# A mixture-of-experts tile loop: TensorE reads a tile's expert number once, one step early, and keeps it for the W2 products

## The edit

`expert(t)` is called once for each tile: for tile 0 ahead of the loop, and for tile t+3 in step t, between `hidden(t+2)` and `hidden_transposes(t+1)`. The register is kept in a dictionary, used by `hidden` one step later and by `down` three steps later, and then given up.

```
@@ def hidden(t):
                 p = t % 2
-                e = expert(t)
+                e = experts[t]
@@ def down(t):
                 p = t % 2
-                e = expert(t)
+                e = experts.pop(t)
@@ the loop
+            experts[0] = expert(0)
             for t in range(-3, STEPS):
                 if t + 3 < STEPS:
                     tile_transposes(t + 3)
                 if 0 <= t + 2 < STEPS:
                     hidden(t + 2)
+                if 0 < t + 3 < STEPS:
+                    experts[t + 3] = expert(t + 3)
                 if 0 <= t + 1 < STEPS:
                     hidden_transposes(t + 1)
                 if 0 <= t:
                     down(t)
```

More of the change, by code:

```diff
@@ L1124, in expert @@
                 return bass.ds(pe.value_load(tab[0:1, t:t + 1], min_val=0, max_val=NE - 1), 1)
+            experts = {}
             def hidden(t):
                 p = t % 2
-                e = expert(t)
+                e = experts[t]
                 pe.wait_ge(s_tc, t + 1)
```

## The program it belongs to

```
g = t @ gate_w.T + gate_b                     # 16 experts
top_vals, top_idx = jax.lax.top_k(g, 4)       # 4 of them for each token
route_w = softmax(top_vals)
h = t_flat @ mlp1_w[e].T + mlp1_b[e]          # 192 -> 768, for each expert e
a = min(x_glu, 7) * sigmoid(1.702 * x_glu) * (clip(x_lin, -7, 7) + 1)     # 384
y = a @ mlp2_w[e].T + mlp2_b[e]               # 384 -> 192
out = x + sum over e of comb[n, e] * y
```

## Baseline

| | |
|---|---|
| median of 3 runs | 607.11 us (600.91 to 621.76) |
| the profiled execution's own time | 600.92 us |
| its span in the profile | 599.0 us |
| TensorE products busy | 426.2 us, 71% |
| TensorE weight loads busy | 282.2 us, 47% |
| VectorE | 328.3 us, 55% |
| GpSimd | 301.8 us, 50% |
| ScalarE | 245.1 us, 41% |

### Profiler output for the unedited kernel

The page is one execution under the profiler, slowest core; times in us unless marked ns, Lnnn a source line. Parts: engine busy times, 40 slices in busy tenths (PEclk is TensorE's granted clock), DMA queues, the critical chain, the costliest instruction groups (busy, mean ns, idle before and its releaser), DMA issues.

```text
span 599.0 us, 10513 instructions
## 1 busy us (share of the span) xinstructions
PE 426.2 (71%) x2889; PEld 282.2 (47%) x2889; DVE 328.3 (55%) x836; ACT 245.1 (41%) x570; POOL 301.8 (50%) x362
## 2 busy tenths in 40 slices
PE   0017659498989733896888888888888888888840
PEld 0005118165666422453455555555555555555530
DVE  0577784464665438873355555555555555555530
ACT  0765533243544211100445555554444554554420
POOL 7788600004223420001377777677777777777640
PEclk9999999697988955555799999999999999999995
DMA  8887537200000000011133333333333333333335
GB/s 229 243 210 188 156 89 199 89 2 15 13 22 20 14 15 19 22 49 46 38 56 56 57 58 60 56 61 59 56 57 56 57 59 59 59 58 61 49 34 105
DMA packets 36430, 42.65 MB, mean 71 GB/s; under 512 B 8730, under 2 KB 27692, under 8 KB 36380
## 3 DMA queue, kind: packets, MB, share of 16 engines
q0 software_dynamic: 16976, 18.94, 20.4%
q1 hardware_dynamic: 17694, 22.25, 13.3%
q10 hardware_dynamic: 1710, 0.80, 0.5%
HBM read 27.48 MB, written 14.49 MB: 70 GB/s over the span
## 4 chain that ended last, share of the span: by engine, by line
PE 56%; DVE 19%; issue 11%; DMA 4%; ACT 4%; POOL 2%; SPq 1%; DVEq 0%; ACTq 0%; POOLq 0%
PE pair L1157 7%; PE pair L1135 7%; PE pair L1139 4%; PE pair L1137 4%; PE pair L1136 4%; PE pair L1138 4%; DMA WQK<-in_m 3%; DVE R L693 3%; DVE R L698 3%; PE pair L1146 3%; PE pair L1099 3%; PE pair L1098 2%; PE pair L1120 2%; DVE W1s L396 1%; PE pair L1032 1%
## 5 line engine op out<-in xcount | busy, mean ns | idle before, releaser
L693 DVE TENSOR_SCALAR R<-pair 128x384 f32<-128x384 f32 x79 | 44.1, 558 | 124.2 <-PE pair L1139 124.2
L358 POOL DMA_INDIRECT R<-t_dram,Li x79 | 77.8, 984 | 24.3 <-issue 23.8
L367 POOL DMA_INDIRECT out<-R,Li x40 | 66.9, 1673 | 39.3 <-ACT R L861 25.2
L849 ACT ACTIVATE R<-pair 128x384 f32<-128x384 f32 x79 | 38.7, 490 | 116.5 <-PE pair L1139 116.5
L1135 PE MATMUL pair<-W1s,R 128*128 x158 | 52.8, 334 | 41.5 <-DVE R L698 26.3
L367 POOL DMA_INDIRECT acc_odd<-R,Li x39 | 64.8, 1662 | 26.9 <-ACT R L861 20.5
L1157 PE MATMUL pair<-W2s,R 128*128 x711 | 73.4, 247 | 1.3 <-ACT R L861 0.8
L297 POOL DMA_INDIRECT R<-in_x,idx_sb x42 | 54.8, 1306 | 13.5 <-issue 12.5
L1157 PEld LDWEIGHTS pair<-W2s,R 128*128 128x128 f16 x711 | 51.6, 97 | 14.2 <-issue 3.4
L1139 PE MATMUL pair<-W1s,R 67*128 x158 | 52.4, 332 | 0.0
L1138 PE MATMUL pair<-W1s,R 128*128 x158 | 52.1, 330 | 0.0
(11 more groups left out here) (229 smaller groups left out, 843.9 us busy)
## 6 DMA issues: line engine op xcount, KB each, us to landing
h_all<-in_m1a SPq DMA_DIRECT2D x11, 384.0 KB
WQK<-in_m SPq DMA_DIRECT2D x11, 288.0 KB
h_all<-in_m1c SPq DMA_DIRECT2D x11, 192.0 KB
WA<-in_m1a SPq DMA_DIRECT2D x5, 384.0 KB
acc_odd<-lz SPq DMA_DIRECT2D x17, 96.0 KB, 1.7
W1s<-W1s SPq DMA_DIRECT2D x1, 1536.0 KB, 10.1
t_dram<-R SPq DMA_DIRECT2D x8, 192.0 KB, 2.0
out<-h_all SPq DMA_DIRECT2D x8, 192.0 KB, 2.0
```

Source lines behind the costliest of these rows:

```text
L358: po.indirect_dma_start(out=Gr32[:, t % RING, :], out_offset=None, in_=t_dram, in_offset=bass.IndirectOffsetOnAxis(ap=Li[:, t:t + 1], axis ...
L367: po.indirect_dma_start(out=(out, acc_odd)[t % 2], out_offset=bass.IndirectOffsetOnAxis(ap=Li[:, t:t + 1], axis=0), in_=yv[:, t % 4, :], i ...
L693: ve.tensor_scalar(lin[:, p, :], bank[2 + 2 * p][:, 0:HID], (LIMIT + 1) * S1, (1 - LIMIT) * S1, ALU.min, ALU.max).then_inc(s_lin, 1)
```

## A guess before measuring

TensorE's instruction queue was taken to bound the kernel at 3.64 us a step, with GpSimd next at 3.26. Savings of 27.0 + 0.5 + 3.1 = 30.6 us took the profiled 600.9 to 570.3; 572 was forecast, range 563 to 590.

## Timing with the edit

Change in run time: -5.3%.

The changed kernel took 573.4 us (median of 4 runs, 569.85 to 585.61), the kernel before 611.59 in the same series: a ratio of 0.9474, 95% interval 0.933 to 0.9618. Run again later on another occasion it was 0.9572 (0.9451 to 0.9694). Some executions of any of these kernels are slowed by a state of the chip; the ratios leave those out, the medians and ranges do not. The profiled execution took 569.85 us, its span is 568.0 (before 600.92 and 599.0).

What follows compares the result with a forecast made beforehand.

Steps and rivals of the forecast that it cites:

- The gap is the load's, not VectorE's: TensorE's idle before the first W1 product (L1135), 0.54 us each, 38.3 in all, comes from hidden's expert-number load.
- hidden anyway: Rival: VectorE's L698 really releases L1135, so a step stays about 3.55 us and the time 594; chance 0.10.
- The queue is full: TensorE's instruction queue is always at work, 3.7 us a step; one load less brings the step to 3.05.
- The moved load is covered: down's load, moved ahead of L1146, hides behind W1 products or stands open by up to 0.1 us a step.
- slower: Rival: the moved load stands open ahead of L1146, costing 0.45 us a step, 633 us; chance 0.03.
- GpSimd takes over: GpSimd's scatter, gather and issue gaps bound the changed loop at 3.26 us a step, saving 27.0 us; chance 0.65.
- a shorter step makes scatters longer: In the loop, busier VectorE sharing GpSimd's port lengthens scatters; if all took 1.73 us, step 3.32, time 574.5.
- Late gathers: Rival: gathers in the loop land too late for TensorE, a step of 3.38 us, 579 us; chance 0.22.
- Head: Before the first scatter: the 0.46 us gap at the first L1135 goes, the scatter comes 0.5 us earlier.
- Tail: After scatter 72: TensorE starts 1.65 us nearer to it and gaps of 1.44 go, together 3.1 us.

Runs made afterwards that it cites:

- two loads in the covered place: Changed kernel with a second load a step, for down, also behind the W1 products: 599.39 us.
- one load in the uncovered place: Kernel before with one load a step, left where hidden's load stood (ahead of the first W1 product), its register kept for down: 585.46 us, again 577.45.
- the relieved kernel: Changed kernel with gathers for the first 8 tiles only, later tiles reading rows already in their slot: 560.18 us.
- few gathers: Gathers for the first 8 tiles only, in the changed kernel (560.18 us), the kernel before (613.82) and the one with one load in its old place (558.72).
- the kernel without loads: Changed kernel with tile 0's expert register used for all tiles, so no load in the loop: 593.56 us.
- the kernel with the product in PSUM: Changed kernel with VectorE's gated product (L698) written back into its PSUM bank, so L705 reads one operand from PSUM: 578.0 us.

## Looking back

### Why the prediction was right

*The number.* 572 was forecast for the median and 573.4 measured, 570.3 for the profiled execution and 569.85 measured. By the two ratios the gain is 5.3% and 4.3%, where 572 against 607 is 5.8%: the forecast is at the better end.

*The gap is the load's, not VectorE's.* Right. The name "DVE R L698" for 46 of 71 waits was wrong, as the 0.65 us between L698's end and L1135 had said; with one load less the idle is gone, and with two again it is back under "issue" in another place. The rival "hidden anyway" (594) falls. Its sum was off besides: the terms it names, 1.64 + 0.16 + 2 x 0.57 + 0.49, make 3.43 and not 3.55, which would be some 586 us.

*The queue is full.* Right, and shown from both sides: two loads in the covered place bring the step back to 3.61, one load in the uncovered place leaves it at 3.28 to 3.34. The forecast had TensorE's step at 3.0 to 3.1; relieved of gathers it is 2.97, just below. One load less took 0.67 us off TensorE's step, a little over the 0.65 taken. The load may cost the queue more than that, since in the relieved kernel the array is never idle for 0.2 us or more but twice, 0.6 us in all (310 to 530 us): there the array all but sets the pace. The queue does get ahead once it has less to issue than the array has work: with few gathers the load in the old place is nearly covered.

*The moved load is covered.* Right within its bounds: L1148 starts 0.17 us after L1141 (444.46 to 444.63), as before (445.43 to 445.59). That step is one of the better ones: over 320 to 540 us the mean is 0.23, at most 0.43, against 0.17 before and 0.17 in the kernel without loads. So the moved load stands open by 0.06 us a step, within the bounds of 0 and 0.1, and costs nothing as GpSimd is slower. The rival "slower" has its mechanism, though not its condition: with two loads in a row the gap of 0.47 does open there.

*GpSimd takes over.* Right. Few gathers give 22 us in the changed kernel and nothing in the one before. The step is 3.29 where 3.26 was worked out. The scatters came out at 1.61 and not 1.67, since fewer of them lie beside L705, and the gathers at 1.04 and not 0.99, since some now do. Together they take 2.65, as in the forecast (2.66): the parts are off by 4 and 6%, but L705's stretch has only moved, in part, from the scatters to the gathers. The forecast that a shorter step makes scatters longer did not come true. What makes 3.29 of 3.26 is the idle ahead of a scatter, 0.33 and not 0.30 on average, since a few scatters still wait for L861 or for a landing.

*Late gathers.* Partly there, as 13.7 us of TensorE's waits (0.2 a step, as forecast), and 2.2 us of waits of scatters for L861. They cost little until the gathers were put further ahead: in the kernel with the product in PSUM that gave 5 us of loop, 2.8 of them in the tail.

*Head.* This term came out as 2.0 and not 0.5 (2.3, measured from the first gather), and most of that is chance. The gap of 0.46 went, as said, but the granted clock also rose earlier. The first products of the changed kernel:

```profile
286.86 0.53 PE L1137 MATMUL pair<-W1s,R 128*128 x1
...
289.10 0.47 PE L1139 MATMUL pair<-W1s,R 128*128 x1
289.41 0.33 PE L1140 MATMUL pair<-W1s,R 128*128 x1
```

The products turn from 0.32 us apart (1.2 GHz) to 0.16 (2.4 GHz) at 289.4, 2.6 us after the first W1 product; before they do so at 292.4, 5.1 us after it. The missing gap did not bring this about: in the repeat of the changed kernel, which has no gap there either, they turn 5.75 us after it (310.00 to 315.75), and the first scatter follows the first gather by 15.77 us, against 14.19 in the first profile and 16.52 before. In that profile this stretch is 0.75 shorter than before, near the forecast. What decides when the clock rises was not tried. So some 1.6 us of the 30.9 are luck of the profiled execution.

*Tail.* 3.6 and not 3.1. The last gather started 1.88 us after scatter 72, as its shorter scatter and the 0.30 gap had it.

### What to carry to other kernels

An engine that is idle once a step with its work ready may be waiting for its own queue of instructions: add up what the queue has to issue (loads of registers, register operations) and hold it against the step, before believing the name of a releaser. Then work out the next engine's own step, issue gaps included, since that and not the removed wait gives the gain: 0.67 us were freed here and 0.35 gained. And where GpSimd issues the DMAs, look for VectorE instructions with both operands in SBUF beside them; one operand in PSUM took them out of the way.

### What was not expected of the hardware

- One value less to load into a TensorE register took 0.67 us off TensorE's step, while the load's own instructions last 0.30 (TENSOR_LOAD), 0.15 (the register operation) and 0.02 us (SEQ_ASSERT); register operations of 0.046 us each stand about 0.12 apart (six of L1157 between 445.8 and 446.4 us in the kernel before).
- One VectorE instruction of 0.55 us stretches an indirect DMA's issue that starts behind it by up to 0.38 us, the more the earlier in it the DMA starts, leaves one alone that started 0.04 us or more ahead of it, and does nothing when it reads one operand from PSUM.
- With GpSimd's instructions back to back, 0.30 us lie between any two of them, in every run.
- The stages ahead of the loop differ by up to 33 us between runs of kernels that are the same up to there. What differs in them was not tried.
